# Combine weights of a mixture of experts: from selector products on TensorE to a broadcast DMA

**Profile.** The page is one execution under the profiler, slowest core; times in us unless marked ns, Lnnn a source line. Parts: engine busy times, 40 slices in busy tenths (PEclk is TensorE's granted clock), DMA queues, the critical chain, the costliest instruction groups (busy, mean ns, idle before and its releaser), DMA issues. The chain is left out here.

```text
span 2236.0 us, 42977 instructions
## 1 busy us (share of the span) xinstructions
PE 1897.8 (85%) x13139; PEld 1329.6 (59%) x13139; DVE 1715.8 (77%) x3616; ACT 1224.8 (55%) x2385; POOL 809.3 (36%) x716
## 2 busy tenths in 40 slices
PE   3775999999879999999999988998989985666666
PEld 2443666666557777777777756666666663444343
DVE  5665888888667787787778747788788784898986
ACT  1443666666556766766766635555555643443442
POOL 0332444444345455555555531111121210344443
PEclk9996999999979999999999989999999996787887
DMA  6665222222100000000000000000000000011110
GB/s 216 161 178 141 86 84 84 84 84 84 29 1 1 1 0 0 0 0 0 0 0 0 1 1 1 0 0 0 0 0 0 0 0 19 28 42 38 38 38 24
DMA packets 112785, 81.91 MB, mean 37 GB/s; under 512 B 13960, under 2 KB 105344, under 8 KB 112096
## 3 DMA queue, kind: packets, MB, share of 16 engines
q1 hardware_dynamic: 109000, 75.05, 11.4%
q10 hardware_dynamic: 3736, 6.25, 0.8%
HBM read 49.77 MB, written 27.30 MB: 34 GB/s over the span
## 5 line engine op out<-in xcount | busy, mean ns | idle before, releaser
L1162 POOL TENSOR_TENSOR b_hidlow<-b_hid,b_hidhigh 128x512 fp32r<-128x512 f32 x272 | 350.9, 1290 | 334.6 <-ACT b_hidhigh L1205 334.6
L889 ACT ACTIVATE a_prob<-a_t 128x512 f32<-128x512 f32 x384 | 208.4, 595 | 117.6 <-PE a_t L771 117.6
L1225 ACT ACTIVATE b_act_g<-b_g 128x512 f32<-128x512 f32 x272 | 162.4, 597 | 166.6 <-PE b_c L1118 163.7
L928 DVE TENSOR_REDUCE a_negmax<-a_s 128x4 f32<-128x1024 f32 (+1 forms) x192 | 231.7, 1218 | 24.0 <-PE a_s L750 24.0
L1336 DVE TENSOR_TENSOR b_gu<-b_act_g,b_u 128x512 f32<-128x512 f32 x256 | 174.6, 682 | 90.5 <-ACT b_act_g L1225 90.3
L704 POOL TENSOR_SCALAR_AFFINE_SELECT a_prob<-a_prob 128x512 f32<-128x512 f32 (+1 forms) x192 | 150.3, 814 | 247.0 <-DVE a_mparts L936 244.2
L1205 ACT CAST b_hidhigh<-b_hid 128x512 fp32r<-128x512 f32 x272 | 167.7, 617 | 45.2 <-DVE b_hid L1345 44.2
L1345 DVE TENSOR_TENSOR b_hid<-b_gu,b_c 128x512 f32<-128x512 f32 x256 | 174.3, 681 | 4.2
L1694 POOL TENSOR_TENSOR c_adtu<-upto,c_adt 128x512 f32<-128x512 f32 x64 | 64.7, 1042 | 262.0 <-DVE c_adt L1773 262.0
L1129 PE MATMUL b_out<-b_hidhigh,b_wdhigh 128*128 128x512 f32 x272 | 154.2, 567 | 1.4 <-POOL b_hidlow L1162 1.4
L1529 PE MATMUL c_p<-wconv,c_hpad 128*128 128x256 f32 x512 | 121.5, 387 | 0.0
(11 more groups left out here) (337 smaller groups left out, 4903.0 us busy)
## 6 DMA issues: line engine op xcount, KB each, us to landing
parts_q<-a_partq SPq DMA_DIRECT2D x128, 128.0 KB, 2.3
a_qst<-parts_q SPq DMA_DIRECT2D x128, 128.0 KB
a_kst<-parts_k SPq DMA_DIRECT2D x256, 48.0 KB
parts_k<-a_partk SPq DMA_DIRECT2D x48, 128.0 KB, 2.4
a_kst<-parts_k SPq DMA_DIRECT2D x128, 32.0 KB
d_xg<-xT SPq DMA_DIRECT2D x16, 256.0 KB, 2.3
d_mod<-modrows SPq DMA_DIRECT2D x16, 256.0 KB, 3.1
out<-xT SPq DMA_DIRECT2D x16, 256.0 KB, 2.1
```

The source lines that it names most:

```text
L889: nc.scalar.activation(out, src, ACT.Exp, scale=float(HD) ** -0.5).then_inc(exp_done, 1)
L928: nc.vector.tensor_reduce(out, src, X, ALU.max, negate=True).then_inc(max_done, 1)
L1162: nc.gpsimd.tensor_tensor(hidp[1][:, slot, :], hid[:, (p + s) % 2, :], hidp[0][:, slot, :].bitcast(F32), ALU.subtract).then_inc(hlow_done, 1)
L1225: nc.scalar.activation(act_g[:, (p + s) % 2, :], ps_g[(p + s) % 2][:], ACT.Silu).then_inc(silu_done, 1)
```

**Old kernel.**

| what | value |
|---|---|
| median of 3 runs (lowest to highest) | 2236.65 us (2232.67 to 2239.23) |
| the profiled execution: its own time, its span | 2238.9 us, 2236.0 us |
| mean granted TensorE clock (share of full speed) | 0.939 |
| busy share of the span: TensorE, VectorE, ScalarE, GpSimd | 85%, 77%, 55%, 36% |
| 700 to 1300 us: silu L1225, 243 of them | 145.1 us busy, 597 ns each |
| the same stretch: first product L1336, 229 of them | 156.2 us busy, 682 ns each; 74.4 us idle before |
| the same stretch: low part L1162, 244 of them | 314.8 us busy, 1290 ns each |
| 1000 to 1100 us, busy: TensorE, VectorE, ScalarE, GpSimd | 100.00, 81.41, 65.88, 52.19 us |

**Reference program.**

```python
combine = jnp.zeros((T, E), xf.dtype).at[jnp.arange(T)[:, None], topk_idx].add(tw)   # T tokens, E = 32 experts

def expert_step(acc, inp):
    gu, dn, c = inp
    g = xf @ gu[:I].T                    # I = 64
    u = xf @ gu[I:].T
    o = jax.nn.silu(g) * u @ dn.T
    return (acc + c[:, None] * o, None)
routed, _ = jax.lax.scan(expert_step, jnp.zeros_like(xf), (experts_gate_up, experts_down, combine.T))
sh = jax.nn.silu(xf @ shared_gate_w.T) * (xf @ shared_up_w.T)
return (routed + sh @ shared_down_w.T)
```

**Change tried.** The combine weights are transposed in F32 to 32 x 512, stored to a DRAM tensor, and read back by DMAs that spread each expert's row over 64 partitions, four pairs (a quarter) at a time, into a double buffer of 2 x 4 pairs (`weight`). The selector matrix, the selector product and the three-part BF16 split of the weights go. ScalarE writes silu to PSUM (`ps_a`, for pairs) in the banks of the former selector product; VectorE multiplies weights by the up product first, then by the silu. The work for a coming group is moved: centre and variance of its norm stand at steps 14 and 15 two groups ahead of it, and one group ahead of it the rest of the norm at steps 0 to 2, the router at step 3, the transpose at step 12.

```diff
@@ -129,7 +129,6 @@
         for j in range(3):
             at = 64 * r + HALF // 2 * j
             LATE.append((k.selm[at:at + HALF // 2, :], d["c_selm"][0:HALF // 2, 0:HALF // 2 * P]))
-    k.sele = load("sele", [3 * NEXP, PAIRS * P], d["c_sele"], BF16, when=LATE)
     for n in ("wq", "wk", "wv", "wo"):
         k.w[n] = load(n, [P, P], d[n])
     k.bo = load("bo", [P, 1], d["bo"])
@@ -1018,8 +1017,10 @@
 
         hparts = [[sb(f"h{n}{s}", [P, GROUP], F32R) for n in ("high", "low")] for s in range(2)]
         wparts = [[sb(f"w{m}{n}", [P, (PAIRS + 1) * P], F32R) for n in ("high", "low")] for m in "gud"]
-        cT = [sb(f"cT{s}", [3 * NEXP, GROUP], BF16) for s in range(2)]
-        act_g = sb("act_g", [P, 2, GROUP])
+        cT = sb("cT", [NEXP, GROUP])
+        QUARTER = PAIRS // 4
+        weight = sb("weight", [P, 2 * QUARTER, GROUP])
+        act_s = sb("act_s", [P, GROUP])
         gu = sb("gu", [P, 2, GROUP])
         hid = sb("hid", [P, 2, GROUP])
         hidp = [sb(f"hid{n}", [P, SLOTS, GROUP], F32R) for n in ("high", "low")]
@@ -1032,16 +1033,16 @@
         top8, cnt, tot = sb("top8", [P, TILES, 8]), sb("cnt", [P, TILES]), sb("tot", [P, TILES])
 
         goes8, goes32 = grp("goes8"), full("goes32")
-        cparts = sb("cparts", [P, TILES, 3 * NEXP], BF16)
-        crest = full("crest")
         ps_ln, ps_out = pb("ln"), pb("out")
-        ps_g, ps_u, ps_c = ([pb(f"{n}{s}") for s in range(2)] for n in "guc")
+        ps_g, ps_u, ps_a = ([pb(f"{n}{s}") for s in range(2)] for n in "gua")
         ps_route = ps_ln[:, 0:TILES * NEXP].rearrange("p (t e) -> p t e", e=NEXP)
-        ps_cT = ps_ln[0:3 * NEXP, 0:GROUP // 2].bitcast(BF16)
+        ps_cT = ps_ln[0:NEXP, :]
         ps_col = ps_ln[:, 0:TILES]
         ln = norm_parts(sem, sb, "ln")
-        h_ready, high_done, low_done, whigh_done, wsplit_done, logits, sig_done, cparts_ready, cT_ready, cT_done = (
-            sem(n) for n in ("h", "hhigh", "hlow", "whigh", "wsplit", "logits", "sig", "cparts", "cT", "cTdone"))
+        h_ready, high_done, low_done, whigh_done, wsplit_done, logits, sig_done, wts_ready, cT_ready, cT_done = (
+            sem(n) for n in ("h", "hhigh", "hlow", "whigh", "wsplit", "logits", "sig", "wts", "cT", "cTdone"))
+        stored = sem("cstored")
+        loaded = [sem(f"cloaded{c}") for c in range(2)]
         guc, silu_done, gu_done, rsteps, hid_done, hhigh_done, hlow_done, down_done, x_done, steps = (
             sem(n) for n in ("guc", "silu", "gu", "rsteps", "hid", "hidhigh", "hidlow", "down", "x", "steps"))
         NP = PAIRS + 1
@@ -1059,9 +1060,37 @@
                 with eng.Fori(0, G // 2 - 2) as i:
                     body(2 * i + 2, 0)
                     body(2 * i + 3, 1)
-            body(G - 2, 0)
-            body(G - 1, 1, last=True)
+            body(G - 2, 0, ahead=1)
+            body(G - 1, 1, ahead=0)
             finish(G - 1)
+
+        @block.sync
+        def _(sp):
+            def spread_weights(i, s):
+
+                sp.wait_ge(cT_done, i + 1)
+                sp.sem_inc(k.passed, 1)
+                sp.dma_start(k.combine[:, ds(i * GROUP, GROUP)], cT[:]).then_inc(stored, 16)
+                sp.wait_ge(stored, 16 * (i + 1))
+                sp.sem_inc(k.passed, 1)
+                for c in range(4):
+
+                    if c >= 2:
+                        sp.wait_ge(hid_done, NP * i + QUARTER * (c - 1) + 2)
+                    elif not isinstance(i, int) or i:
+                        sp.wait_ge(hid_done, NP * (i - 1) + QUARTER * (c + 3) + 2)
+                    sp.sem_inc(k.passed, 1)
+                    at = QUARTER * (c % 2)
+                    for r in range(2):
+                        rows = k.combine.rearrange("(q p r) t -> q r p t", q=4, r=2)[c, r, :, ds(i * GROUP, GROUP)]
+                        sp.dma_start(weight[EI * r:EI * (r + 1), at:at + QUARTER, :],
+                                     rows.partition_broadcast(EI)).then_inc(loaded[c % 2], 16)
+
+            spread_weights(0, 0)
+            spread_weights(1, 1)
+            with sp.Fori(1, G // 2) as i:
+                for s in range(2):
+                    spread_weights(2 * i + s, s)
 
         @block.tensor
         def _(pe):
@@ -1073,9 +1102,9 @@
                 last.then_inc(logits, 1)
 
             def turn(i, s):
-                pe.wait_ge(cparts_ready, i + 1)
+                pe.wait_ge(wts_ready, i + 1)
                 for t in range(TILES):
-                    last = nc.tensor.transpose(ps_cT[:, t * P:(t + 1) * P], cparts[:, t, :], k.identb[:])
+                    last = nc.tensor.transpose(ps_cT[:, t * P:(t + 1) * P], wts[:, t, :], k.ident[:])
                 last.then_inc(cT_ready, 1)
 
             def centre(i, s):
@@ -1092,6 +1121,8 @@
                 norm_centre_pe(nc, k, ln, k.xT[:, ds(i * GROUP, GROUP)], ps_ln[:])
                 for f in (var, spread, route, turn):
                     f(i, s)
+                for f in (centre, var):
+                    f(i + 1, 1 - s)
 
             def up(i, s, p, first):
 
@@ -1111,11 +1142,6 @@
                         pe.wait_ge(hid_done, NP * i + p + 1)
                     for j, (wp, hp) in enumerate(((whigh, low), (wlow, high), (whigh, high))):
                         last = nc.tensor.matmul(ps[(p + s) % 2][:], wp[:, w], hp[:], start=(j == 0), stop=(j == 2))
-                if p == 0:
-                    pe.wait_ge(cT_done, i + 1)
-                if p < PAIRS:
-                    pe.wait_ge(hid_done, NP * i + p + 1)
-                    last = nc.tensor.matmul(ps_c[(p + s) % 2][:], k.sele[:, w], cT[s][:], start=True, stop=True)
                 last.then_inc(guc, 1)
 
             def down(i, s, p):
@@ -1130,8 +1156,9 @@
                                             start=(p == 0 and j == 0), stop=(p == NP - 1 and j == 2))
                 last.then_inc(down_done, 1)
 
-            def body(i, s, first=False, last=False):
-                between = {} if last else {0: centre, 1: var, 3: spread, 5: route, 16: turn}
+            def body(i, s, first=False, ahead=2):
+                between = {} if not ahead else {0: spread, 3: route, 12: turn}
+                early = {} if ahead < 2 else {14: centre, 15: var}
                 for p in range(NP):
                     up(i, s, p, first)
                     if p >= LAG:
@@ -1140,6 +1167,8 @@
                         down(i - 1, 1 - s, NP + p - LAG)
                     if p in between:
                         between[p](i + 1, 1 - s)
+                    if p in early:
+                        early[p](i + 2, s)
 
             def finish(i):
                 for p in range(NP - LAG, NP):
@@ -1192,7 +1221,9 @@
 
             def turn(i, s):
                 act.wait_ge(cT_ready, i + 1)
-                nc.scalar.copy(cT[s][:], ps_cT).then_inc(cT_done, 1)
+                if not isinstance(i, int) or i:
+                    act.wait_ge(stored, 16 * i)
+                nc.scalar.copy(cT[:], ps_cT).then_inc(cT_done, 1)
 
             def high_h(i, s):
                 act.wait_ge(h_ready, i + 1)
@@ -1213,22 +1244,26 @@
                         scale_square(i, s)
                 for f in (deviation, shift, high_h, score_all, turn):
                     f(i, s)
-
-            def body(i, s, first=False, last=False):
-                between = {} if last else {0: (scale_square,), 1: (deviation,), 4: (shift, high_h), 5: (score_all,), 16: (turn,)}
+                for f in (scale_square, deviation):
+                    f(i + 1, 1 - s)
+
+            def body(i, s, first=False, ahead=2):
+                between = {} if not ahead else {2: (shift, high_h), 3: (score_all,), 12: (turn,)}
+                early = {} if ahead < 2 else {14: scale_square, 15: deviation}
                 for p in range(NP):
                     act.wait_ge(guc, NP * i + p + 1)
-                    if p == 1:
+                    if not first or p >= 2:
                         act.wait_ge(hid_done, NP * i + p + 1)
-                    elif not first or p >= 2:
-                        act.wait_ge(gu_done, PAIRS * i + (p - 1 if p else 0))
-                    nc.scalar.activation(act_g[:, (p + s) % 2, :], ps_g[(p + s) % 2][:], ACT.Silu).then_inc(silu_done, 1)
+                    out = ps_a[(p + s) % 2][:] if p < PAIRS else act_s[:]
+                    nc.scalar.activation(out, ps_g[(p + s) % 2][:], ACT.Silu).then_inc(silu_done, 1)
                     if p > 0:
                         high_hidden(i, s, p - 1)
                     elif not first:
                         high_hidden(i - 1, 1 - s, NP - 1)
                     for step in between.get(p, ()):
                         step(i + 1, 1 - s)
+                    if p in early:
+                        early[p](i + 2, s)
 
             bodies(act, route_all, body, lambda i: high_hidden(i, 1, NP - 1))
 
@@ -1311,35 +1346,25 @@
                 rc.end(nc.vector.reciprocal(tot[:], tot[:]))
                 yield
                 rc.begin()
```

(60 more changed lines are left out.)

**Outcome.** The edit cost 1.3% of the run time.

The changed kernel takes 2266.57 us (median of 4 runs, 2265.26 to 2269.19) against 2237.09 us for the kernel before in the same comparison: ratio 1.0129, 95% interval 1.0114 to 1.0144, 1.3% slower.

The account below looks back on a forecast made before the run. TensorE was taken to pace the experts stage, with VectorE the limit in half of each group after the change. 29 us saved less 6 us at the start gave -23 us: 2213 us, 8 times in 10 between 2186 and 2240.

Parts of the forecast that it names:

- the new order of the two products only loosens waits: VectorE's products and silu in PSUM, experts stage: sizes stay the same, waits only loosen; no time was put on it.
- TensorE is never idle, nine matmuls are 2.06 us a pair: Experts stage: TensorE sets the pace; dropping the selector product takes a pair from 2.29 to 2.06 us, at most 59 us.
- VectorE keeps its 2.30 us a pair in the router phase: Router phase: some 8 pairs per group stay at 2.30 us, costing 1.9 of 3.7 us per group; 29 us left.
- One megabyte lands in about 5 us, the start costs 6 us: Weight loads: four pairs' megabyte lands in about 5 us; store and first load before the first group cost perhaps 6 us once.
- The slower way that was named: Weight loads: a quarter takes 11 us, groups 44 us, kernel about 2275 us; slower by any way had 0.11.

**Why the prediction was wrong.**

The forecast was 2213 us, range 2186 to 2240, faster with 0.80. Measured were 2266.57 us, 1.3% slower than before (interval 1.1% to 1.4%).

**Main cause.** The new order of waits made VectorE's loop body longer, 339 instructions instead of 318, and a body of that length is fetched anew in every pass. At each of five jumps back VectorE stood still for 7.1 to 9.0 us, because the instruction fetch shares the DMA engines with the new weight loads: the packet of instructions started 5.4 to 7.4 us after the branch, and 1.0 us after it in the same loop without the loads. The five groups are 31.2 us longer in sum. With 32 of those waits taken out of the body (307 instructions) and all loads kept, the kernel took 2231.26 us, 35.3 us less. With the long body kept and the loads taken away it took 2235.79 us. With the kernel before, which has no such loads, made as long (342 instructions) it took 2236.44 us, as before. Either one alone is cheap; the loss needs both. The stop after the branch agrees with the Trainium skill, "Runtime: NRT & Kernel Launch", section on instruction fetch mechanics, by which a taken branch to a target outside what the engine holds forces a DMA fetch before execution goes on.

**The failed step: what the sum contained.** The prediction asked what each engine does and how fast loads land, and had no term for instruction supply. It said that the new order of the two products only loosens waits, but separate waits are instructions, and they made the loop longer. Nothing in the sum could produce the largest number of the result, the 31.2 us of the five stops. Without them, in the kernel with the short loop, the time of 2231.26 us lies inside the range, but as a gain of 6 us where 23 were forecast; the rest is the term on VectorE below. The profile had the hint: the DMA row of the kernel before is empty in this stage, so its loop ran without fetching, and the change both adds waits to that loop and fills that row.

**"TensorE is never idle, nine matmuls are 2.06 us a pair": held.** With GpSimd's operation cut from 512 to 64 columns a pair took 2.05 us and the group 38.6 us at best, 3.7 us under the 42.3 of before, which is the forecast worth of one matmul in ten (59 us over 16 groups) once VectorE doesn't hold TensorE up.

**"VectorE keeps its 2.30 us a pair in the router phase": right mechanism, wrong size.** The same seven pairs took 2.54 us each, 1.7 us more per group than forecast. That VectorE's router work sets the length of a group was right: with 16 of its 24 router operations left out of the kernel with the short loop, a group fell from 41.95 to 39.5 us. The price had been read off the kernel before as if it belonged to the operations. It belongs to their timing against GpSimd: VectorE's small SBUF operations take 0.2 to 0.4 us, or 1.0 to 1.4 us when they run into GpSimd's 1.29 us low part; with that operation cut to 64 columns none was longer than 0.5 us. Before, four of 28 did per group; after, five of 24, among them two new ones at 1.25 and 1.21 us. Instead of 1.8 us a group saved 0.4 us. The Trainium skill, "SBUF — State Buffer", section on rules for kernel authors, says that a VectorE instruction with two SBUF inputs or in a two-port mode and a GpSimd instruction (for two inputs, one that reads SBUF) don't run at once: the second to issue waits until the first is done. The trace agrees: an operation with two SBUF inputs took 1.25 us beside the full GpSimd operation and 0.28 us beside the cut one.

**"One megabyte lands in about 5 us, the start costs 6 us": the first mis-sized, the second nearly right.** A megabyte (four pairs' weights) took 8.7 us from its first issue to its last landing (median of 64; 8.8 us ahead of the stop at 902.6 us), a half of it 7.1 us. The 5 us came from 256 KB in 3.1 us, with most of those 3.1 us taken for a part that doesn't grow with size; no row showed that. The first product came 8.4 us later (638.49 to 646.84), the first group ended 6.4 us later. Off the start the mistake cost little, as a quarter is due only every 8 to 9 us: in the ordinary groups the first product waited 0.3 to 0.8 us for its weights, and these groups stayed at 42.0 us in the kernel without the loads.

**The slower way that was named** (a quarter takes 11 us, loads pace the groups, 2275 us) came near the time by the wrong cause: a quarter took 8.7 us, and ahead of the stop at 902.6 us the weights had landed 7 us before VectorE went on.

**TensorE's clock, a rival for part of the loss.** TensorE stood still for 4.5 to 6.3 us at each of the five stops and was then granted 1.2 GHz for 3 or 7 us. The long groups exceed those of before by VectorE's idle time less 1.5 to 1.6 us in either case. From VectorE's first product after a stop to the end of the group it took 3.96 us, and 3.24 us in the kernel without the loads, whose clock didn't fall: an estimate from these two gives the clock at most 0.7 us a jump, some 3.5 of the 31.2 us.

**Sum.** Start +6.4 us, five jumps +31.2, the other intervals -5.3: the stage ends 32.2 us later. The rest of the kernel took 5.3 us less; all traces vary by that much there, and the reason is open.

**What to carry to other kernels.**

Before adding instructions to an engine's hardware loop, count those that it has, waits included, and look whether the instruction queues are silent in that stage: 21 more instructions on one engine decided this case. A wait can often be moved to another engine that already waits there. Where small VectorE operations alternate with GpSimd work, a change of the period changes which of them collide, so their durations can't be carried over from the old trace.

**What the runs showed of the hardware.**

- VectorE's bodies of 307 and 318 instructions weren't fetched again; those of 339 and 342 were, 24 or 25 packets of 8 KB in 430 us (0.20 MB). Where between 318 and 339 the step lies wasn't tried.
- A jump back with a fetch cost 0.8 us of a group in a kernel with idle DMA engines, none in the kernel before made longer, where VectorE waited 1.1 and 1.8 us for silu ahead of the next two products anyway, and 5.5 to 7.5 us (against the same groups of before) with weight loads running.
- From the branch to the start of the instruction packet it was 1.0 us at ten jumps with idle DMA engines and 5.4 to 7.4 us at five jumps with weight loads running.
- TensorE, idle for 4.5 to 6.3 us at the five stops, was granted 1.2 GHz for 3 or 7 us towards or at their end; in the kernel without the loads its clock didn't fall in the loop.
- Taking 16 router operations out of each group but the first made the kernel before 19.1 us slower (2238.53 to 2257.62 us) and the changed kernel with the short VectorE loop 38.7 us faster (2231.26 to 2192.61 us).
- Silu written to PSUM took 581 ns against 597 ns to SBUF.
